# Variances of a layer norm as rows in column tiles, with separate timetables for the first and last pair, in a fused attention and feed-forward kernel

### Which function is being tuned?

```python
def _L0_attn_ref(input, Wq, Wk, Wv, Wo, bo):           # branch A
    rx = _rotate(input, sin, cos)
    q = rx @ Wq.T
    k = rx @ Wk.T
    v = input @ Wv.T
...
    return out @ Wo.T + bo

def _layer(x, wqkv, qs, ksc, wo, lg, lb, w1, b1, w2, b2):  # branch B, twice
    h = shift_token(x)
    qkv = h @ wqkv
...
    q = l2norm(q) * qs
    k = l2norm(k) * ksc
    q, k = rotary_xpos(q, k)
    o = local_attention(q, k, v)
...
    x = x + o @ wo
    h = shift_token(x)
    mu = h.mean(-1, keepdims=True)
    var = h.var(-1, keepdims=True)
    h = (h - mu) / jnp.sqrt(var + 1e-05) * lg + lb
    h = h @ w1 + b1
    a, g = jnp.split(h, 2, axis=-1)
    h = a * jax.nn.gelu(g, approximate=False)
    x = x + h @ w2 + b2
    return x

xn = _layernorm(x, axis=-1)
x = x + _L0_attn_ref(xn, ...) + _L0_ffn_ref(xn, ...)
```

### What does the change do?

It does four things.

- "var" now holds a 128x32 block of 1/128 as weights and streams the squares, 128 columns for each tile, into four column tiles: tile t's variances come out as rows, the same on 32 partitions. "spread" multiplies this block of reciprocal roots with ROWS, whose block t has ones in the single row 32t, which picks tile t's row and copies it to all partitions. ScalarE and VectorE work on 128x128 elements in between instead of 128x4, with one Exp fewer.
- The first and last pair have tables of their own (FIRST and LAST), and all numbers of the common table are new.
- The first projection's weights are fetched ahead of the attention weights; those are turned after the first projection of the first pair. VectorE no longer waits for the memsets before the first pair's statistics, and it makes its constants and rotation tables after normalising the first pair.
- "evac_x" writes the shifted copy first and has a semaphore for it, and the projections wait for that one.

The diff, with the tables and the unchanged lines cut:

```diff
--- before.py
+++ after.py
@@ -78,81 +78,232 @@
-PERIOD = 16451
+PERIOD = 16499
 TIMES = {
...
+FIRST = {
     "load": (0,),
-    "stats": (1934,),
-    "unit_x": (2724,),
-    "turn_x": (2860,),
-    "proj_qk": (5288, 6300, 7079, 9010, 19421, 19801, 20690, 21420),
+    "stats": (7567,),
+    "unit_x": (17160,),
+    "turn_x": (21714,),
+    "proj_qk": (23416, 28682, 33236, 37036, 49531, 49832, 50377, 51042),
...
+}
+LAST = {
+    "load": (31179,),
+    "stats": (32184,),
+    "proj_qk": (35029, 36081, 37860, 39280, 268093, 278124, 302293, 328775),
+    "wo": (171720, 475252),
+    "final": (530025,),
...
 }
@@ -168,9 +319,15 @@
 
+def stands(name, i, k, turns):
+
+    table = FIRST if i == 0 else LAST if i == turns - 1 else TIMES
+    return i * PERIOD + table[name][k]
+
+
 def steps_of(engine, turns):
 
-    steps = [(i * PERIOD + at, name, i, k) for name in ENGINE_STEPS[engine] for k, at in enumerate(TIMES[name])
+    steps = [(stands(name, i, k, turns), name, i, k) for name in ENGINE_STEPS[engine] for k in range(len(TIMES[name]))
              for i in range(turns)]
...
 
-def emptied_at(name, k):
+def emptied_at(name, i, k, turns):
 
     if name == "values":
-        return TIMES["evac_ob"][k - A_DOUBLES] if k >= A_DOUBLES else TIMES["evac_oa"][k // 2]
-    return max(TIMES[by][1 if by == "mask_k" else k] for by in EMPTIED_BY[name])
+        return stands("evac_ob", i, k - A_DOUBLES, turns) if k >= A_DOUBLES else stands("evac_oa", i, k // 2, turns)
+    return max(stands(by, i, 1 if by == "mask_k" else k, turns) for by in EMPTIED_BY[name])
 
@@ -222,18 +379,20 @@
         count, fills, free_from, last = [0] * BANKS, [0] * BANKS, [-10 ** 9] * BANKS, [None] * BANKS
+
+        free_from[BANKS - 1], last[BANKS - 1] = stands("q_a", 0, 0, turns), (BANKS, 1)
         for key in self.steps["tensor"]:
...
                 continue
-            n = self.pair_of_banks(free_from) if name in DOUBLES else self.one_bank(free_from, i * PERIOD + TIMES[name][k])
+            n = self.pair_of_banks(free_from) if name in DOUBLES else self.one_bank(free_from, stands(name, i, k, turns))
             taken = range(n, n + (2 if name in DOUBLES else 1))
...
             for m in taken:
-                free_from[m], last[m] = i * PERIOD + emptied_at(name, k), (n, count[n])
+                free_from[m], last[m] = emptied_at(name, i, k, turns), (n, count[n])
 
@@ -271,7 +430,8 @@
         CENTRE = sb("CENTRE", [P, P])
-        MEAN = sb("MEAN", [P, 1])
+        MEAN = sb("MEAN", [P, SLOT])
+        ROWS = sb("ROWS", [P, TILES, P])
         WAT = sb("WAT", [P, 4, P])
@@ -323,7 +483,7 @@
         HSQ = sb("HSQ", [P, N])
-        HGUESS, HHALF, HRSTD = sb("HGUESS", [P, TILES]), sb("HHALF", [P, TILES]), sb("HRSTD", [P, TILES])
+        HGUESS, HRSTD = sb("HGUESS", [P, P]), sb("HRSTD", [P, P])
         GEL = sb("GEL", [P, 2, N])
@@ -346,13 +506,15 @@
         filled = [sem(f"filled{n}") for n in range(BANKS)]
-        emptied = [sem(f"emptied{n}") for n in range(BANKS)]
+        wat_ready = sem("wat_ready")
+        emptied = [sem(f"emptied{n}") for n in range(BANKS)] + [wat_ready]
 
...
         first_loaded, projection_loaded, tables_loaded = sem("first_loaded"), sem("projection_loaded"), sem("tables_loaded")
+        attention_loaded, shifted_ready = sem("attention_loaded"), sem("shifted_ready")
         weights_loaded, out_stored = sem("weights_loaded"), sem("out_stored")
         constants_ready, masks_ready, tables_ready = sem("constants_ready"), sem("masks_ready"), sem("tables_ready")
-        weights_turned, wat_ready = sem("weights_turned"), sem("wat_ready")
+        weights_turned = sem("weights_turned")
         weights_ready, wo_ordered = sem("weights_ready"), sem("wo_ordered")
@@ -429,9 +591,9 @@
             sp.dma_start(CONST[:, :], consts[:, 0:kept]).then_inc(first_loaded, 16)
+            sp.dma_start(WQKV[:, 0, :], wqkv[0]).then_inc(projection_loaded, 16)
             for n, w in enumerate((wq, wk, wv, wo_a)):
-                sp.dma_start(WA[:, n, :], w).then_inc(first_loaded, 16)
-            sp.dma_start(WQKV[:, 0, :], wqkv[0]).then_inc(projection_loaded, 16)
+                sp.dma_start(WA[:, n, :], w).then_inc(attention_loaded, 16)
             sp.dma_start(STAGE[:, 0:width - kept], consts[:, kept:width]).then_inc(tables_loaded, 16)
...
 
-        ALL_FIRST, ALL_TABLES = 16 * 5, 16 * (1 + 2 * DEPTH)
+        ALL_ATTENTION, ALL_TABLES = 16 * 4, 16 * (1 + 2 * DEPTH)
         ALL_WEIGHTS = 16 * (1 + DEPTH - 1 + DEPTH * (2 + 3 * len(HC) + 3))
@@ -467,7 +629,7 @@
             pool.memset(VA[:, :, :, :], 0.0).then_inc(constants_ready, 1)
-            pool.wait_ge(first_loaded, ALL_FIRST)
+            pool.wait_ge(first_loaded, 16)
 
@@ -522,13 +684,15 @@
         def _(act):
-            act.wait_ge(constants_ready, 7)
             act.preload_act_table_set(EXP_TABLES)
-            act.wait_ge(first_loaded, ALL_FIRST)
-            for h in range(2):
-                act.activation(SQ[:, DB * h:DB * h + DB].rearrange("p (m j d) -> p m j d", m=2, d=DA),
-                               WA[:, 3, DB * h:DB * h + DB].rearrange("p (j m d) -> p m j d", m=2, d=DA),
-                               ACT.Copy).then_inc(wo_ordered, 1)
+
+            def order_wo():
+                act.wait_ge(attention_loaded, ALL_ATTENTION)
+                for h in range(2):
+                    act.activation(HIDT[:, 0, DB * h:DB * h + DB].rearrange("p (m j d) -> p m j d", m=2, d=DA),
+                                   WA[:, 3, DB * h:DB * h + DB].rearrange("p (j m d) -> p m j d", m=2, d=DA),
+                                   ACT.Copy).then_inc(wo_ordered, 1)
+
             tabled = [n for n, step in enumerate(plan.steps["scalar"]) if step[0] in ("gelu", "exps", "guess", "guess_x", "guess_h")]
@@ -538,16 +702,20 @@
                     act.activation(NV[:, 2, :], NV[:, 1, :], ACT.Exp, scale=-0.5).then_inc(rstd_guess, 1)
+                    if i == 0:
+                        act.wait_ge(constants_ready, 7)
                 elif name == "evac_x":
...
                         taken(act, "wo", i - 2, 0)
-                    act.activation(XT[:, :], b[:, :], ACT.Copy)
                     bt = by_sequence(b[:, :])
                     act.activation(H0[0:64, i % 2, :, 0:T], bt[0:64], ACT.Copy)
-                    act.activation(H0[64:P, i % 2, :, 1:T + 1], bt[64:P], ACT.Copy).then_inc(empties("turn_x", i), 1)
+                    act.activation(H0[64:P, i % 2, :, 1:T + 1], bt[64:P], ACT.Copy).then_inc(shifted_ready, 1)
+                    act.activation(XT[:, :], b[:, :], ACT.Copy).then_inc(empties("turn_x", i), 1)
+                    if i == 0:
+                        order_wo()
                 elif name == "evac_rx":
@@ -621,10 +789,12 @@
                     b = full(act, "var", i, k)
-                    act.activation(b[:, 4:8], b[:, 0:4], ACT.Ln, bias=EPS_C[:, 0:1]).then_inc(hvar_ln, 1)
+                    act.activation(b[:, P:2 * P], b[:, 0:P], ACT.Ln, bias=EPS_C[:, 0:1]).then_inc(hvar_ln, 1)
+                    old = plan.before("guess_h", i, k, 1)
+                    if old:
+                        taken(act, "var", *old)
                     act.wait_ge(hvar_ln, nth("guess_h", i, k))
-                    act.activation(b[:, 8:12], b[:, 4:8], ACT.Exp, scale=-0.5)
-                    act.activation(HGUESS[:, :], b[:, 4:8], ACT.Exp, scale=-0.5).then_inc(hrstd_guess, 1)
+                    act.activation(HGUESS[:, :], b[:, P:2 * P], ACT.Exp, scale=-0.5).then_inc(hrstd_guess, 1)
                 elif name == "gelu":
@@ -645,16 +815,17 @@
         def _(dve):
-            dve.wait_ge(constants_ready, 7)
-
-            tabled = []
-
             def first_constants():
-                dve.wait_ge(first_loaded, ALL_FIRST)
+                dve.wait_ge(constants_ready, 7)
+                dve.wait_ge(first_loaded, 16)
                 dve.tensor_copy(IDENT_B[:, :], IDENT).then_inc(masks_ready, 1)
                 dve.tensor_scalar(CENTRE[:, :], IDENT, -1.0 / P, None, ALU.add).then_inc(masks_ready, 1)
+
+                dve.tensor_copy(ROWS[:, :, :], IDENT[:, 0:P:SLOT, None].to_broadcast([P, TILES, P])).then_inc(masks_ready, 1)
+
+            def turned_weights():
                 dve.wait_ge(weights_turned, 1)
-                dve.tensor_copy(WAT[:, :, :], by_tile(two_banks[0][:, 0:512])).then_inc(wat_ready, 1)
+                dve.tensor_copy(WAT[:, :, :], by_tile(two_banks[3][:, 512:1024])).then_inc(wat_ready, 1)
 
@@ -692,12 +863,6 @@
             for name, i, k in plan.steps["vector"]:
-                if (name, i, k) == ("unit_x", 0, 0):
-                    first_constants()
-                elif (name, i, k) == ("mask_k", 0, 0) or (name, i, k) == ("sines", 0, 0):
-                    if not tabled:
-                        rotation_tables()
-                        tabled.append(name)
                 if name == "stats":
@@ -720,6 +885,10 @@
                     ins.then_inc(xn_ready, 1)
+                    if i == 0:
```

(174 more changed lines are left out.)

161 lines of the change are left out of this document (90 added, 71 removed).

### What does the profiler show before the change?

One profiled execution on the slowest core, in us unless ns is written; L12 is line 12 of the kernel. 1 busy time (PEld: TensorE's weight loads), 2 busy tenths in 40 slices (PEclk: granted clock), 3 DMA queues, 4 the chain that ended last, 5 costly groups with the idle time before them and its releaser, 6 DMA issues.

```text
span 1034.2 us, 29123 instructions
## 1 busy us (share of the span) xinstructions
PE 964.5 (93%) x10716; PEld 605.8 (59%) x10716; DVE 790.7 (76%) x1328; ACT 793.5 (77%) x2810; POOL 688.5 (67%) x683
## 2 busy tenths in 40 slices
PE   4799999999999999999999999999999999999876
PEld 2465565656656565655757566565665656565463
DVE  4776987778777887769878798778877788785942
ACT  3795878878688786987779786887868878698751
POOL 4845895469854795658946588556984579574650
PEclk9898999999999999999999999999999999999998
DMA  6000000000000000000000000000000000000000
GB/s 198 2 2 1 2 2 2 12 2 2 12 3 12 2 2 12 3 12 2 12 1 3 12 2 12 2 12 1 3 11 3 12 2 2 12 3 2 2 12 11
DMA packets 14935, 10.65 MB, mean 10 GB/s; under 512 B 3491, under 2 KB 14029, under 8 KB 14797
## 3 DMA queue, kind: packets, MB, share of 16 engines
q1 hardware_dynamic: 10572, 6.70, 2.2%
q10 hardware_dynamic: 4224, 2.10, 0.7%
HBM read 6.69 MB, written 2.10 MB: 9 GB/s over the span
## 4 chain that ended last, share of the span: by engine, by line
PE 49%; POOL 24%; ACT 11%; issue 9%; DVE 6%; DMA 0%; POOLq 0%; SPq 0%; DVEq 0%; ACTq 0%
PE ps L1093 8%; ACT PROB L605 8%; POOL AN L513 7%; POOL PROB L520 7%; POOL AN L494 7%; PE ps L1016 6%; PE ps L1067 5%; PE ps L973 5%; PE ps L1050 4%; PE ps L931 3%; PE ps L1100 2%; PE ps L964 2%; PE ps L937 2%; PE ps L1085 2%; PE ps L944 2%
## 5 line engine op out<-in xcount | busy, mean ns | idle before, releaser
L520 POOL TENSOR_TENSOR PROB<-PROB,RSUM 128x1024 f32<-128x1024 f32 x160 | 301.5, 1895 | 171.7 <-DVE RSUM L794 171.7
L605 ACT ACTIVATE PROB<-ps,NMAX 128x128 f32<-128x128 f32 (+1 forms) x1024 | 387.4, 428 | 36.5 <-DVE NMAX L781 30.9
L605 ACT ACTIVATION_READ_ACCUMULATOR PROB<-ps,NMAX 128x1 f32 x1024 | 246.7, 242 | 0.0
L781 DVE TENSOR_REDUCE NMAX<-ps 128x8 f32<-128x1024 f32 (+1 forms) x160 | 193.3, 1217 | 51.1 <-PE ps L973 34.4
L1016 PE MATMUL ps<-CONST,PROB 128*128 128x128 f32 x1280 | 188.2, 280 | 10.9 <-POOL PROB L520 5.8
L1016 PEld LDWEIGHTS ps<-CONST,PROB 128*128 128x128 f32 x1280 | 144.1, 142 | 70.8 <-issue 57.9
L494 POOL TENSOR_TENSOR AN<-AN,T 128x1024 f32<-128x1024 f32 x64 | 151.2, 2362 | 8.8 <-DVE AN L759 8.8
L931 PE MATMUL ps<-WQKV,H 128*128 128x512 f32 x256 | 125.7, 614 | 9.1 <-DVE PT L789 7.1
L612 ACT ACTIVATE PT<-ps 128x512 f32<-128x512 f32 x160 | 95.7, 603 | 47.5 <-PE ps L1016 45.2
L789 DVE COPY PT<-ps 128x512 f32<-128x512 f32 x160 | 108.0, 679 | 22.8 <-PE ps L1016 21.8
L513 POOL TENSOR_TENSOR AN<-AN,NN 128x1024 f32<-128x1024 f32 x64 | 121.7, 1902 | 4.4 <-POOL NN L508 0.4
(11 more groups left out here) (121 smaller groups left out, 1551.0 us busy)
## 6 DMA issues: line engine op xcount, KB each, us to landing
X<-in_L_attn_input SPq DMA_DIRECT2D x8, 256.0 KB, 2.8
out<-OUT ACTq DMA_DIRECT2D x8, 256.0 KB, 2.2
WQKV<-in_L_ffn_wqkv SPq DMA_DIRECT2D x2, 768.0 KB, 6.5
W<-in_L_ffn_w SPq DMA_DIRECT2D x2, 341.0 KB
KMA<-in_constants SPq DMA_DIRECT2D x1, 640.0 KB, 5.7
WO<-in_L_ffn_wo SPq DMA_DIRECT2D x2, 256.0 KB
CONST<-in_constants SPq DMA_DIRECT2D x1, 322.0 KB, 3.1
W<-in_L_ffn_w SPq DMA_DIRECT2D x4, 64.0 KB
```

What stands on the lines that cost most here:

```text
L520: pool.tensor_tensor(p, p, RSUM[:, r, 0:2 * heads, None].to_broadcast([P, 2 * heads, 1024 // (2 * heads)]), ALU.mult).then_inc(shares_read ...
L605: ins = act.activation(p, b[:, c], ACT.Exp, bias=NMAX[:, r % 4, one], accum_out=SUM[:, r % 4, one])
L781: dve.tensor_reduce(NMAX[:, double_slot(i, k) % 4, 0:2 * heads], b[:, :].rearrange("p (h k) -> p h k", h=2 * heads), AX_X, ALU.max, negate ...
```

### What were the times without the change?

| | before |
|---|---|
| time, median of 3 runs | 1038.85 us (1036.62 to 1040.3) |
| the profiled execution's own time | 1036.02 us |
| its span | 1034.2 us |
| mean granted TensorE clock | 0.989 |
| TensorE matmul (PE) busy | 964.5 us, 93% |
| TensorE weight load (PEld) busy | 605.8 us, 59% |
| VectorE (DVE) busy | 790.7 us, 76% |
| ScalarE (ACT) busy | 793.5 us, 77% |
| GpSimd (POOL) busy | 688.5 us, 67% |

### Did it help?

New time over old: 0.9929, so faster.

The changed kernel takes 1029.2 us (median of 5 runs, 1028.95 to 1031.29) beside 1036.62 us for the kernel before in 5 runs. The ratio is 0.9929, 95% interval 0.991 to 0.9948: 0.7% faster, about 7.4 us. The profiled execution of the changed kernel, 1031.29 us, is the slowest of its five, so the two traces differ by less than the medians: spans of 1029.4 and 1034.2 us.

A forecast was written before the change was run, and what follows sets the result against it. The prediction took TensorE to bound the kernel, busy for 116.15 of 120 us in the middle. Its terms, 11 + 4 + 2 = 17 us off 1038.85 us, gave 1022 us, range 1011 to 1034.

The forecast's parts named there:

- the variance products: Var products, 16 stages: 1.01 us each would become 0.32 us, 0.69 us less, 16 times: 11 us.
- the start: Kernel's start: normalising first with projection weights fetched earlier, 3 us; rotation tables built earlier, perhaps 1 us more.
- the tail: End of the kernel, last 14 us one dependent chain: its new order was counted at 2 us.
- what TensorE is spared shortens every pair: All pairs: TensorE, busy 116.15 of 120 us, sets the pace, so work taken from it shortens each pair.
- the wider Ln, Exp and Newton steps: Between var and spread on ScalarE and VectorE: added work has slack and mostly does not show; no time given.
- a slower end: Middle: worse-fitting timetables raise TensorE idle from 3.85 to 8 us per 120, losing 33 us: about 1055 us; slower 0.06.
- the rotation tables: Start: building them before the first sums, instead of between them and the sines, may give 1 us.

### Why the prediction's time was too low

The forecast was 1022 us, 17 us less than 1038.85. It was made of 11 us from the variance products, 4 from the start and 2 from the tail. Measured were 1029.2 us and a gain of 7.4 us. The direction was right; the main term of the sum was not. That the time still fell into the stated range is partly luck: the first pair's own table, which stood in no term, gained more than the new common table, which stood in none either, cost in the middle.

Some words first. "Var" is the stage of products that makes the variances, "spread" the stage that copies their reciprocal roots, HRSTD, over the partitions. "A pair" is the mean time from one pair's opening transposes to the next pair's, over four pairs in the middle of the trace, at a granted clock of 1.00. Each kernel was traced once.

**The variance products: 11 us forecast, 3.1 us in the trace.** The price of the products was nearly right. A stage took 1.00 us and takes 0.43 us now (8.01 and 3.41 us for eight stages), 0.57 us less, where 0.69 us had been read off the value products, which run 128x32 weights in the same four column tiles. The Trainium skill, page "TensorE: Matmul & The Clock Gate", Part 3 on packing small matmuls, says that products at different tile positions run concurrently in the array, and the trace agrees: four products of 128 columns in four column tiles take 0.43 us here, and the four of the spread, of as many columns but with weights 128 wide, take 1.16. The step that failed is the next one, that what TensorE is spared shortens every pair because it is busy for 97% of the middle, and that the wider Ln, Exp and Newton steps (the three VectorE operations) have slack. They had not: with the variance change alone a pair took 123.00 us, 0.45 us more than the 122.55 before, and the kernel was no faster (ratio 1.0013, interval 0.9996 to 1.003). In the changed kernel it does pay, but only in part: with the old variances put back there, a pair took 0.45 us more, and the span was 1032.5 instead of 1029.4 us (ratios to the kernel before of 0.9974 and 0.9929).

**The main cause.** Most of what the shorter variance products gave TensorE went into waiting for the longer chain behind them, and what the new common timetable costs took more than the rest; the net gain came from the start. Between var and spread stands a serial chain: Ln and Exp on ScalarE, three dependent operations on VectorE. On 128x128 instead of 128x4 elements the VectorE operations take 0.30 us each instead of 0.16, and Ln 0.34 instead of 0.24; from the start of Ln to the end of the chain it is 1.83 us instead of 1.18 in one and the same layer norm. TensorE has a fixed list of other steps to do meanwhile, and runs out of them. With the variance change alone it waited 5.9 us for HRSTD in eight layer norms, 1.5 us a pair, where the kernel before had no such wait in the middle; the products had given back 1.15 us a pair. Leaving out two of the three VectorE operations cut that wait to 1.1 us in the eight and brought the pair to 121.93 us, 0.62 us under the kernel before. In the changed kernel the new timetable puts more TensorE work between var and spread in one of the two layer norms of a pair, so only the other one waits, 0.70 us a pair; with the same two operations left out, a pair fell from 122.88 to 122.18 us and the kernel to 1025.2 us. The Trainium skill, page "Perfetto Trace Analysis", section Identifying the Most-Contended Engine, says that matmul busy time is not a good measure of how close a kernel is to its roofline; here 97% busy hid that the pace hung on short waits too.

**The new timetables in the middle: not in the sum at all, except as the way to a slower end.** With the old variances in the changed kernel a pair took 123.33 us, so the new common timetable costs 0.78 us a pair against the old one; TensorE is busy 0.29 us and idle 0.49 us longer. The variance change then gives back 0.45 us in this timetable, and 0.33 us a pair is the net loss. The forecast had named this way to a slower kernel, with 4 us of idle time more in each 120; the idle time rose by 1.2 us a pair, and more than half of that is the wait for HRSTD, 0.70 us. Why the new order is slower with the old variances was not run down to one step: in its trace PE waits for the exponentials on ScalarE at four places, 6.9 us in four pairs, where the kernel before has no such wait, and it has lost others. That these waits are the cause is not shown.

**The start: 4 us forecast, 7.9 us in the trace.** The second pair opens at 92.6 instead of 100.5 us. Fetching the projection's weights first and turning the attention weights later brought the first projection forward from 12.76 to 9.97 us, close to the 3 us that were forecast for it. At the second pair's opening all the set-up code together is worth 2.3 us: with the new variances and the old timetable it opens at 98.5 us with the new set-up and at 100.8 us without. So the 4 us given to the set-up, of which 1 was for the rotation tables, were too much. The other 5.9 us, from 98.5 to 92.6, come with the new timetables, and there from the first pair's own table, which the forecast had passed over: with the new common table for that pair it opens at 103.5 us and the kernel has a ratio of 1.0023 instead of 0.9929. These are windows of the kernel before, of the changed one, and of the changed one with one common table, each up to the second pair's opening:

```profile
0.00:100.50 100.50, 77.05 (x812) 48.52 (x812) 65.97 (x142) 63.49 (x234) 59.04 (x63) 0.93 0.18 52
```

```profile
0.00:92.60 92.60, 72.60 (x812) 44.19 (x812) 65.18 (x142) 63.13 (x233) 58.05 (x61) 0.98 0.20 57
```

```profile
0.00:103.50 103.50, 78.08 (x812) 48.39 (x812) 65.21 (x143) 63.45 (x233) 59.39 (x64) 0.92 0.18 51
```

TensorE does the same 812 matmul records in all three. Against the kernel before, 3.4 us of the 7.9 are less idle time (20.0 instead of 23.45) and 4.5 us are shorter busy time, with a mean granted clock of 0.98 instead of 0.93. Of the busy time the variances can claim one stage, 0.6 us. The forecast counted waits and left the clock out. One wait shows how the two go together: with the common table TensorE waited 4.86 us for the scaled keys and queries, and its next eight records of transposes took 1.97 us where eight take 1.04 us at full clock; the changed kernel has no such wait before the same step.

This split is bookkeeping and not a price of the clock. With the old variances put back into the changed kernel the clock is 0.96 up to the second opening; TensorE is busy 2.9 us longer there and idle 2.1 us less, and the pair opens only 0.8 us later, at 93.4 us. The clock also differs between executions of one kernel: that of the kernel before lies between 0.984 and 0.994 over 44 executions, and in one set it took 1038.54 us at 0.987 and 1032.89 us at 0.994. The changed kernel's five lie between 0.994 and 0.998, and took 1031.2 and 1031.3 us at 0.994, in another set. So the clock may have a part in the 7.4 us; how much was not separated.

**The tail: 2 us forecast, 0.1 us in the trace.** From the eighth pair's opening to the end it is 198.6 us before and 198.5 after, both at a mean clock of 0.98. The last pair's own table is worth 0.8 us against the new common one (198.5 and 199.3). That is less than two traces with the same steps in this stretch can differ by: with the old table and the new variances it took 202.1 us at a clock of 0.95 in the kernel with the old set-up, and 198.8 us at 0.98 in the one with the new set-up. So no gain of the last pair's table is shown.

So the balance of the two traces is -7.9 us at the start, +3.2 us over the six pairs in the middle, and -0.1 us at the end. With the old variances put back into the changed kernel it is -7.1, +5.9 and -0.5 us, 1.7 us less in all: without the variance change, most of what the start gains is lost again in the middle.

### What carries over to other kernels?

In a kernel with a fixed order on each engine, the product that feeds a chain on other engines and the product that ends it belong together: price the time from the first one to the second, not the products alone, and compare it with the work that stands in between on the busy engine. Making the first product shorter while the chain gets longer gives waiting instead of time, even on an engine that is busy for 97% of the stretch. To see what a change to a repeated stage is worth, measure the period between two openings of that stage in the trace; a total mixes it with the start, where a better order was worth 7.9 us here, and with the clock that an execution happened to get. And put each part of a change back by itself: here the variance change brought nothing in the old timetable and 3.1 us in the new one.

### What was not expected of the hardware?

A lower granted clock goes with the longer start of the kernel before. There it was down in the stretch where TensorE waited 5.1 us until 28.16 us (0.76 over 20 to 30 us), and once more without a long wait ahead of it. Two windows of 2 us, the kernel before:

```profile
80.00:82.00 2.00, 2.00 (x22) 2.00 (x22) 0.76 (x1) 0.00 (x0) 0.93 (x1) 1.00 0.00 0
...
84.00:86.00 2.00, 0.90 (x4) 0.50 (x3) 1.90 (x10) 1.60 (x7) 0.00 (x0) 0.50 0.00 0
```

The second window is at 0.50, the lower level of 1.2 GHz; from 82 to 84 us the mean was 0.79, and from 90 us on it was 1.00 again. Ahead of that TensorE was busy without a gap, from 79.3 to 82.7 us with one-column products (the variances and the folding of the biases), and its only wait nearby, 1.1 us before the spread at 85.5 us, came when the clock was already down. In the changed kernel the clock is 1.00 from 60 us to the second pair's opening, although the one-column products of the biases are still there, from 73.8 to 76.4 us, and a wait of 1.64 us follows before the spread. Neither part of the change does this by itself. With the variance change alone, in the old timetable, the window from 80 to 100 us still shows 0.83, as in the kernel before; and with the old variances put back into the changed kernel the clock is down again, right behind the one-column products, which end at 75.7 us there:

```profile
76.00:83.00 7.00, 6.31 (x44) 4.53 (x35) 5.53 (x23) 5.76 (x21) 1.40 (x1) 0.53 0.00 0
```

Each was seen in one execution, and what decides it was not settled.
